# First FFN step waits for its own w1 tiles; x parts and slabs shifted in K and V; four sums of V's weights on GpSimd

### What is the reference?

```python
_kernel_exp = lambda x: jnp.exp(x - jnp.max(x, axis=-1, keepdims=True))
_layernorm  = lambda x: (x - x.mean(-1)) / jnp.sqrt(x.var(-1) + 1e-5)     # kept dims

def attn(x):                                # x: (16, 2048, 1024) f32, 16 heads of 64
    q, k, v = proj(Wq, bq), proj(Wk, bk), proj(Wv, bv)
    q_kern, k_kern = _kernel_exp(q), _kernel_exp(k)
    kv = jnp.einsum('bhsd,bhse->bhde', k_kern, v)
    denom = jnp.einsum('bhqd,bhd->bhq', q_kern, k_kern.sum(2)) + 1e-06
    y = jnp.einsum('bhqd,bhde->bhqe', q_kern, kv) / denom[..., None]
    return y.transpose(0, 2, 1, 3).reshape(b, s, e) @ Wo.T + bo

def quantize(W):
    return jnp.clip(jnp.round(W / (jnp.mean(jnp.abs(W)) + 1e-5)), -1.0, 1.0)

def ffn(x):                                 # W1: (4096, 1024), W2: (1024, 4096)
    return jax.nn.relu(x @ quantize(W1).T + b1) @ quantize(W2).T + b2

x = _layernorm(x + attn(x))
x = _layernorm(x + ffn(x))
```

### What does the change do?

Six edits. (1) `ffn1(0)` waits for two tiles of `w1s` (32) in place of four (64), and step 2 waits for the four. (2) On SyncE, `load_xt(7, 1)` goes ahead of the first two `load_w1`, `turn_lo` of 6 and 1 go ahead of `turn_hi` of 5, and the loads of tiles 2 and 3 wait until tiles 0 and 1 have landed. (3) The low half of operand 5 signals on `d_xs` in place of `d_xl[0]`. (4) The four sums of V's second half of weights (`t1`, `t3`, `t2`, `n4`) move from VectorE, where they stood among the work of m = 2, to GpSimd (`v_sums`), and ScalarE waits for `g_wt` there. (5) Five x parts of piece 2 go ahead of the low halves of V's first weight sums; the first K product of piece 2 waits for four x parts. (6) The slabs are spread over the pieces in another way.

```diff
--- before.py
+++ after.py
@@ -117,10 +117,8 @@
         for slot in range(8):
             if m == 0:
                 n = 2 if slot == 7 else 0
-            elif m == 7:
-                n = 1 if slot < 6 else 0
             else:
-                n = 2 if 2 <= m <= 5 and slot in (3, 7) else 1
+                n = 2 if slot in ((), (), (3,), (3,), (3,), (3,), (0, 1), ())[m] else 1
             got[m, slot] = range(g, g + n)
             g += n
     assert g == NSLAB
@@ -436,7 +434,7 @@
     d_oa, d_ob = mks("d_oa", 2), mks("d_ob", 2)
     d_qt = d_gsl
 
-    g_con, g_qc, g_xt, g_res = mk("g_con"), mk("g_qc"), mk("g_xt"), mk("g_res")
+    g_con, g_wt, g_qc, g_xt, g_res = mk("g_con"), mk("g_wt"), mk("g_qc"), mk("g_xt"), mk("g_res")
 
     t_k, t_x, t_kv, t_gam, t_kst = mk("t_k"), mk("t_x"), mk("t_kv"), mk("t_gam"), mk("t_kst")
     t_kvt, t_m, t_o, d_xh, d_xl, d_xs = mk("t_kvt"), mk("t_m"), mk("t_o"), mks("d_xh", 2), mks("d_xl", 2), mk("d_xs")
@@ -565,9 +563,11 @@
 
         k = x_pos(g, i)
         if g == 0:
+            if i == 5:
+                return xsl[0], d_xs, 48
             return (xtl[0], xtl[1], xsl[0], xsl[1])[k % 4], d_xl[k % 2], 16 * (k // 2 + 1)
         k -= NPROD
-        return xtl[k % 2], d_xl[k % 2], (64, 48)[k % 2] + 16 * (k // 2 + 1)
+        return xtl[k % 2], d_xl[k % 2], 48 + 16 * (k // 2 + 1)
 
     def hi_slots(g):
 
@@ -843,16 +843,17 @@
         turn_lo(0, 3)
         turn_hi(0, 2)
         turn_lo(0, 4)
+        load_xt(NM - 1, 1)
         for r in range(2):
             e.wait_ge(d_qt[r], QT0 + 32 * NM)
         for j in range(2):
             load_w1(j)
+        turn_lo(0, 6)
+        turn_lo(0, 1)
         turn_hi(0, 5)
-        turn_lo(0, 6)
-        load_xt(NM - 1, 1)
-        turn_lo(0, 1)
         turn_lo(0, 2)
         turn_lo(0, 5)
+        e.wait_ge(d_w1[0], 32)
         for j in range(2, 4):
             load_w1(j)
         e.wait_ge(t_o, 2 * NM)
@@ -878,8 +879,8 @@
             if P == 3:
                 for b in range(2):
                     e.wait_ge(d_x1b[b], 16 * NT)
-                    e.wait_ge(d_xl[b], (64, 48)[b])
-                e.wait_ge(d_xs, 32)
+                    e.wait_ge(d_xl[b], 48)
+                e.wait_ge(d_xs, 48)
                 load_w2_slab(0, 0)
                 load_w2_slab(0, 1)
             for k in w2steps[P]:
@@ -972,7 +973,7 @@
             return last
 
         def k_product(m, i):
-            e.wait_ge(v_xl, n_xl(m) + (i + 1 if m == 1 else X_NEED[i]))
+            e.wait_ge(v_xl, n_xl(m) + (i + 1 if m == 1 else max(4, X_NEED[i]) if m == 2 else X_NEED[i]))
             if m == 1 and i < 4:
                 e.wait_ge(v_ke, i + 1)
             elif i == 0:
@@ -1124,7 +1125,9 @@
                 bank = banks[B1_BANK[i]]
                 if i == 0:
                     if g == 0 and j % 4 == 0:
-                        e.wait_ge(d_w1[j // 4], 64)
+                        e.wait_ge(d_w1[j // 4], 32 if P == 0 else 64)
+                    if P == 2:
+                        e.wait_ge(d_w1[0], 64)
                     if P == 0:
                         e.wait_ge(v_qe, 6 * NM)
                     elif P == 1:
@@ -1253,7 +1256,7 @@
             if n in W_RAW:
                 e.wait_ge(*w_landed(w, p, n))
             else:
-                e.wait_ge(v_wt, n_sum(w, p, n))
+                e.wait_ge(*((g_wt, n_sum(w, p, n) - 12) if (w, p) == ("v", 1) else (v_wt, n_sum(w, p, n))))
             if n == "t3":
 
                 e.wait_ge(t_k, 3) if w == "k" else e.wait_ge(t_x, 10)
@@ -1692,17 +1695,12 @@
 
         def w_sum(w, p, n):
 
-            second = w == "v" and p == 1
             if n == "t1":
-                q12 = wagain["q12"] if second else wbuf[w, p, "q12"]
                 e.wait_ge(v_wlo, n_half(w, p, "q12"))
-                if second:
-                    e.wait_ge(d_wvq[1], 32)
-                e.tensor_tensor(wbuf[w, p, "t1"][:], q12[:], wbuf[w, p, "q11"][:], op=OP.subtract).then_inc(v_wt, 1)
+                e.tensor_tensor(wbuf[w, p, "t1"][:], wbuf[w, p, "q12"][:], wbuf[w, p, "q11"][:],
+                                op=OP.subtract).then_inc(v_wt, 1)
             elif n == "t3":
                 e.wait_ge(v_wlo, n_half(w, p, "q22"))
-                if second:
-                    e.wait_ge(d_wvq[3], 32)
                 e.wait_ge(v_wt, n_sum(w, p, "t1"))
                 t = wbuf[w, p, "t3"]
                 e.tensor_tensor(t[:], wbuf[w, p, "t2"][:], t[:], op=OP.subtract).then_inc(v_wt, 1)
@@ -1712,8 +1710,6 @@
                 e.tensor_tensor(t[:], t[:], wbuf[w, p, "t1"][:], op=OP.subtract).then_inc(v_wt, 1)
             else:
                 e.wait_ge(v_wlo, n_half(w, p, "q21"))
-                if second:
-                    e.wait_ge(d_wvq[2], 32)
                 e.wait_ge(v_wt, n_sum(w, p, "t2"))
                 t = wbuf[w, p, "n4"]
                 e.tensor_tensor(t[:], t[:], wbuf[w, p, "t2"][:], op=OP.subtract).then_inc(v_wt, 1)
@@ -2125,6 +2121,8 @@
             e.wait_ge(s_xo, x_pos(g, i) + 1)
             if g:
                 e.wait_ge(sem, n - 16)
+            elif i == 5:
+                e.wait_ge(d_xl[0], 32)
             elif n > 32:
                 e.wait_ge(sem, n - 32)
             e.tensor_tensor(slot[:], src[:].rearrange("p s d -> p (s d)"), hi_slot(g, i)[0][:],
@@ -2379,17 +2377,17 @@
         w_sum("v", 0, "t1")
         w_sum("v", 0, "t3")
         w_sum("v", 0, "t2")
-        w_lo("v", 0, "t1")
-        w_lo("v", 0, "t2")
-        w_sum("v", 0, "n4")
-        x_lo(2, 0)
         x_sum(2, 3)
-        w_lo("v", 0, "n4")
         x_lo(2, 2)
         x_sum(2, 1)
         x_sum(2, 2)
         x_lo(2, 1)
         x_lo(2, 3)
+        w_lo("v", 0, "t1")
+        w_lo("v", 0, "t2")
+        w_sum("v", 0, "n4")
+        x_lo(2, 0)
+        w_lo("v", 0, "n4")
         w_lo("v", 0, "t3")
         x_lo(2, 4)
         e.wait_ge(d_b1o2, 16)
@@ -2400,10 +2398,6 @@
                 v_c12(m - 1)
             x_late(m)
             side(m, 0)
-            if m == 2:
-                w_sum("v", 1, "t1")
-                w_sum("v", 1, "t3")
-                w_sum("v", 1, "t2")
             k_u2(m)
             if m == 2:
                 w_lo("v", 1, "t2")
@@ -2414,7 +2408,6 @@
             k_u3(m)
             if m == 2:
                 w_lo("v", 1, "t1")
-                w_sum("v", 1, "n4")
                 w_lo("v", 1, "n4")
             side(m, 2)
             k_c22(m)
@@ -2654,6 +2647,22 @@
             e.wait_ge(v_ksr, si + 1)
             e.dma_start(out=ksum_hbm[si, :].rearrange("(a b) -> a b", a=8), in_=ksrow[:, :]).then_inc(d_kso, 16)
 
+        def v_sums():
+            t1, t2, t3, n4 = (wbuf["v", 1, n] for n in ("t1", "t2", "t3", "n4"))
+            e.wait_ge(v_wlo, n_half("v", 1, "q12"))
+            e.wait_ge(d_wvq[1], 32)
+            e.tensor_tensor(t1[:], wagain["q12"][:], wbuf["v", 1, "q11"][:], op=OP.subtract).then_inc(g_wt, 1)
+            e.wait_ge(v_wlo, n_half("v", 1, "q22"))
+            e.wait_ge(d_wvq[3], 32)
+            e.wait_ge(g_wt, 1)
+            e.tensor_tensor(t3[:], t2[:], t3[:], op=OP.subtract).then_inc(g_wt, 1)
+            e.wait_ge(g_wt, 2)
+            e.tensor_tensor(t2[:], t2[:], t1[:], op=OP.subtract).then_inc(g_wt, 1)
+            e.wait_ge(v_wlo, n_half("v", 1, "q21"))
+            e.wait_ge(d_wvq[2], 32)
+            e.wait_ge(g_wt, 3)
+            e.tensor_tensor(n4[:], n4[:], t2[:], op=OP.subtract).then_inc(g_wt, 1)
+
         def w1_sums(j):
 
             qo = qout[j % 2]
@@ -2705,6 +2714,7 @@
             e.memset(vp[k][:].rearrange("p (a b) -> p a b", b=VW)[:, :, HD:VW], 1.0).then_inc(g_con, 1)
         e.wait_ge(g_con, 4)
         e.memset(epsc[:], EPS_LN).then_inc(g_con, 1)
+        v_sums()
         for n in range(28):
             c, i = divmod(n, 7)
             e.wait_ge(v_qwl, n + 1)
```

### Where does the old version spend its time?

How to read it: one execution, slowest core, us unless ns; L and a number is a source line. 1 busy time by engine, 2 the same in 40 slices (tenths; PEclk the granted TensorE clock), 3 DMA queues, 4 the chain that set the end, 5 groups by cost and what they waited for, 6 DMA issues and landing times.

```text
span 2886.7 us, 48958 instructions; the slowest of 8 cores (2875.6 to 2886.7 us)
## 1 busy us (share of the span) xinstructions
PE 2831.8 (98%) x17496; PEld 1641.7 (57%) x17496; DVE 2105.7 (73%) x2629; ACT 878.2 (30%) x1495; POOL 471.7 (16%) x410
## 2 busy tenths in 40 slices
PE   8999999999999999998999999999999999999997
PEld 3444444444444444447888888888844444444443
DVE  7866698888988888874666666665567676767673
ACT  4444311104333333344434433433311111111112
POOL 0011123321111111111111111111122121212110
PEclk9999999999999999999999999999999999999999
DMA  6577633356443534378766767666453333333331
GB/s 197 174 232 243 209 100 121 100 181 180 117 117 102 168 95 110 103 156 249 178 194 174 191 191 195 163 190 196 165 183 117 144 119 140 123 136 127 133 130 44
DMA packets 349420, 446.49 MB, mean 155 GB/s; under 512 B 198832, under 2 KB 264384, under 8 KB 339200
## 3 DMA queue, kind: packets, MB, share of 16 engines
q1 hardware_dynamic: 313600, 312.54, 38.8%
q0 software_dynamic: 35584, 130.84, 12.8%
HBM read 270.29 MB, written 126.89 MB: 138 GB/s over the span
## 4 chain that ended last, share of the span: by engine, by line
PE 84%; DVE 5%; DMA 4%; issue 3%; SPq 1%; ACT 1%; DVEq 0%; ACTq 0%; POOL 0%; POOLq 0%
PE p L1151 14%; PE p L1153 14%; PE p L1196 13%; PE p L1197 13%; PE p L967 7%; PE p L969 7%; PE p L970 7%; PE p L1117 1%; PE p L1114 1%; PE p L1112 1%; PE p L1116 1%; PE p L1113 1%; PE p L1115 1%; DMA gsl<-w2r 1%; DMA gsl<-w1r 1%
## 5 line engine op out<-in xcount | busy, mean ns | idle before, releaser
L1151 PE MATMUL p<-boph,w1s 128*128 128x256 bf16 x3584 | 784.3, 273 | 12.8 <-DMA w1s<-w1t 12.7
L1153 PE MATMUL p<-bopl,w1s 128*128 128x256 f16 x3584 | 784.3, 273 | 0.0
L1151 PEld LDWEIGHTS p<-boph,w1s 128*128 128x128 fp8e4 x3584 | 351.1, 98 | 54.6 <-issue 13.5
L1153 PEld LDWEIGHTS p<-bopl,w1s 128*128 128x128 fp8e4 x3584 | 351.1, 98 | 41.0
L1196 PE MATMUL p<-w2b,fS 128*128 128x512 fp8e4 x768 | 291.1, 379 | 1.0 <-DVE rb L2307 1.0
L1197 PE MATMUL p<-w2b,lS 128*128 128x512 fp8e4 x768 | 291.1, 379 | 0.0
L1196 PE MATMUL p<-w2b,fA 128*128 128x512 fp8e4 x512 | 194.0, 379 | 0.0
L1197 PE MATMUL p<-w2b,lA 128*128 128x512 fp8e4 x512 | 194.0, 379 | 0.0
L2163 DVE TENSOR_TENSOR lS<-fS 128x2048 f16<-128x2048 f32 x64 | 174.7, 2729 | 4.8
L2163 DVE TENSOR_TENSOR lA<-fA 128x2048 f16<-128x2048 f32 x48 | 131.2, 2733 | 60.1 <-DMA fA<-hd 60.1
L970 PE MATMUL p<-wqT_,xlo 128*128 128x512 bf16 x448 | 169.8, 379 | 0.0
(11 more groups left out here) (331 smaller groups left out, 5630.0 us busy)
## 6 DMA issues: line engine op xcount, KB each, us to landing
hd<-st POOLq DMA_DIRECT2D x128, 512.0 KB, 6.8
fA<-hd SPq DMA_DIRECT2D x64, 1024.0 KB, 6.8
gsl<-w1r SPq DMA_DIRECT2D x32, 512.0 KB, 4.9
gsl<-w2r SPq DMA_DIRECT2D x32, 512.0 KB, 5.0
wsl<-w1r SPq DMA_DIRECT2D x32, 512.0 KB, 3.9
xt<-xtm SPq DMA_DIRECT2D x32, 512.0 KB, 4.0
x1bd<-x POOLq DMA_DIRECT2D x32, 512.0 KB, 3.7
xq<-x1bd SPq DMA_DIRECT2D x32, 512.0 KB, 10.4
```

The lines of the kernel that those rows point to most:

```text
L1151: e.matmul(bank[:, 0:256], w1s[:, j, i, c, :], boph[g % 2][:, i, c::4, :], start=(not adds and c == 0), stop=False, skip_group_check=adds)
L1153: last = e.matmul(bank[:, 0:256], w1s[:, j, i, c, :], bopl[g % 2][:, i, c::4, :], start=False, stop=(c == 3), skip_group_check=adds)
```

### What were the times without the change?

| | |
|---|---|
| median of 3 runs | 2889.7 us (lowest 2889.33) |
| the profiled execution, its own time | 2888.29 us |
| span of the profiled core (core 7, the slowest) | 2886.7 us; all cores 2875.6 to 2886.7 |
| TensorE matmul busy | 2831.8 us, 98% of the span |
| VectorE busy | 2105.7 us, 73% |
| ScalarE busy | 878.2 us, 30% |
| GpSimd busy | 471.7 us, 16% |
| granted TensorE clock, mean of core 7 | 0.995 |

### Did it help?

Run time went down by 0.57%.

The kernel after took 2872.05 and 2874.53 us, 0.9943 of the time before, 95% interval [0.9919, 0.9967]; that is 16.6 us of 2889.9 (mean of three runs of the kernel before), with an interval of 9.5 to 23.4 us.

A forecast was written before the change was run, and what follows sets the result against it. The prediction took TensorE to bound the kernel, its matmuls filling 98% of the span. From 2889.7 us it took 8 at the border to FFN 1 and 1 in K and V, giving about 2880.5 us, range 2874 to 2887.

The forecast's parts named there:

- The term for K and V: K and V, around piece 2: four sums leave VectorE, about 1 us won, between -3 and +4.
- The border's term: Border to the first FFN step: TensorE's 12.68 us wait for w1s shrinks, about 8 us won, between 5 and 12.
- the low half of operand 5: First FFN step: product 5 needs this half, landing near 1307 us; step 1 starts at about 1309.5 instead of 1318.6.
- the moved slabs: The shifted slabs were counted as nothing.
- 4.1 us of waits for u2v: K and V, around piece 2: TensorE waits little there, 4.1 us in three waits for u2v.
- The prediction's fear: K and V, piece 2: VectorE stalls 5 to 10 us behind GpSimd's V sums, TensorE follows; in the adverse case about 2893 us.

### Why was the prediction right about the direction and too small?

The prediction forecast 9 us less (8 at the border to FFN 1, 1 in K and V), with a range of 3 to 16; measured were 16.6 us on one chip (interval 9.5 to 23.4) and 14 on another. The term for K and V failed: it was put at 1 us and measured about 4.5. The border's term was right in its cause and 2 us short.

**The main cause, and it was the one forecast.** The first FFN step waited for four tiles of `w1s` of which it reads one. With the border edits alone (two-tile wait, new order on SyncE's queue) the kernel took 2880.1 us, 9.6 us less in the mean of the core spans. With all edits but the two-tile wait it took 2885.7, TensorE stood 9.6 us at the border again in place of 2.0, and the stretch from the last matmul of the output projection to the last of FFN 1 was 794.9 us (795.7 before, 785.3 after, mean of eight cores). So the new order of the queue alone gives 0.8 us, and the border's 10 us need the two-tile wait; that wait with the old order was not run.

**The border's size: the wrong holder, and one term left out.** The prediction let the low half of operand 5, the sixth of the seven products, hold step 0 until about 1307 us, 7 us into the former wait. It did not: on core 7 that half was issued at 1294.22 and landed 3.1 us later, at 1297.3, and its product began at 1300.5. What stops step 0 after the change, for 1.3 to 2.9 us, is the low half of operand 2: the stop comes after 16 matmuls on all eight cores, two products of eight, and the transpose that ends it on core 7 was issued at 1292.23 and landed 3.9 us later. That the forecast of 8 us came near the idle time won is thus in part luck. What the prediction had left out is the clock. Before the change, windows of core 7 (columns: us, busy time and instructions of PE, PEld, DVE, ACT, POOL, granted clock, DMA share, GB/s):

```profile
1302.00:1312.00 10.00, 0.00 (x0) 0.00 (x0) 1.05 (x2) 0.00 (x0) 2.86 (x2) 0.53 0.90 236
1312.00:1314.00 2.00, 1.50 (x8) 1.08 (x9) 0.24 (x1) 0.00 (x0) 0.00 (x0) 0.50 1.02 305
1314.00:1316.00 2.00, 2.00 (x11) 1.40 (x10) 0.00 (x0) 1.49 (x3) 0.00 (x0) 0.50 0.98 312
1316.00:1318.00 2.00, 2.00 (x19) 1.72 (x18) 0.97 (x2) 0.11 (x2) 0.00 (x0) 0.94 0.96 282
1318.00:1320.00 2.00, 2.00 (x21) 1.78 (x20) 0.67 (x2) 0.96 (x2) 0.00 (x0) 1.00 0.95 249
```

While TensorE was idle the granted clock fell to 0.50, that is 1.2 GHz, and the first 4 us of FFN 1 ran at it: 11 matmuls in 2 us, later 21. After the change six of the eight cores pass the border without that, four in the trace from the second chip. The same stretch less its idle time was 785.1 us before, 783.3 after and 785.3 with the four-tile wait put back: 1.8 us that come with the idle time but stand in no wait. Idle time alone fell by 8.6 us (10.6 to 2.0), close to the 8 forecast; with the clock it makes 10.4.

**K and V: the step that failed.** The prediction gave them 1 us, counted the moved slabs as nothing and did not price the moved x parts. It also took 4.1 us of waits for u2v as all that TensorE lost near the four sums that left VectorE. Of those waits 3.7 us lie at 200 to 262 us; the sums ran at 106 to 116 us on core 7, where TensorE waited 2.4 us for `kk` (sums of K's block products, which VectorE forms out of PSUM). K and V gave about 4.5 us: the first Q matmul came at 638.2 us (mean of three traces with this K and V) in place of 642.7. Waits account for 3.1 of it in the mean of the cores: 1.3 for `kk`, 0.6 for `xlo` at 85 to 108 us and 1.2 for u2k and u2v. Of the rest, part is again the clock: four cores ran at a mean of 0.91 from 108 to 128 us before, behind the `kk` wait, and none after (two others fell at 60 to 85 us there, where none had before). Three edits make up the gain, and they do not simply add: put back one at a time they cost 2.7 us of Q start (slabs), 1.6 (sums) and 3.9 (x parts), some 8 us in all.

- The slabs. ScalarE, in order, stood for slabs of w2 that had not landed and so made u2k and u2v (the partial products that it copies out of PSUM) late; the prediction had the 4.1 us of u2v waits before it and did not ask why ScalarE was late. With the slabs at their former slots alone put back, the waits for both between 200 and 262 us are 1.5 us in the mean of the cores and up to 4.9 (1.2 and 4.2 before, at most 0.2 after), and Q starts 2.7 us later; 1.2 us of that stand in none of these waits and were not traced.
- The V sums. With these alone back on VectorE, Q starts 1.6 us later, and three cores are at a clock of 0.91 from 108 to 128 us again. The prediction's fear, that VectorE would stand behind the slower sums, came true in part: VectorE stood 2.89 us ahead of 110.55 us, because ScalarE could not begin the high half that it needs until GpSimd had ended the third sum at 109.3 (core 7). But the wait of TensorE for `kk` still fell from 2.4 us to 1.15 in the mean.
- The x parts. With these alone in their former order the mean of the core spans rises by 5.4 us (2867.0 to 2872.4) and Q starts at 642.6, so all that K and V had won is gone: TensorE then waits 3.5 us for `xlo` (the low halves of x) at 85 to 108 us. An `xlo`, a two-input operation of VectorE of 0.69 us, took 2.86 when it was begun 0.2 us after a two-input sum on GpSimd. The sums on GpSimd pay only because the x parts were moved out of their way.

The Trainium skill, "SBUF — State Buffer", section "Who interferes with whom", says: "A DVE instruction with two SBUF inputs contends with a GpSimd instruction that reads SBUF". It calls the shared port pair an exclusive lock, and says that issue order decides who blocks. The trace agrees: the sum began first, at 95.41 us, and the `xlo` begun behind it ended 0.55 us after that sum did. An operation with one input in PSUM beside the same kind of sum took its usual 0.68 us (u2k at 106.98 us on core 7 after, the sum from 106.66 to 109.30).

The two parts measured apart make 14.1 us in the mean of the core spans: 9.6 for the border edits alone, and 4.5 for all edits but the two-tile wait, which hold the 0.8 us of the queue's order too. By the same measure the whole change gives 13.3 us on the second chip, so the parts account for it within a microsecond. The 16.6 us are those of the slowest core on the first chip; the 2.5 us more lie inside that figure's interval and were not traced to anything.

**What stays open.** The shares of the slabs, the sums and the x parts rest on one trace each; repeats of the same K and V differ by up to 1 us in Q start, so the 1.6 us of the sums are the least certain. On SyncE's queue the low half of operand 2, which stops step 0, still stands behind the high half of operand 5 (issued at 1290.18), which is needed later; no run changed that. The wait for `xlo` at 60 to 85 us (1.3 us before, 1.5 and 2.0 after) was touched by no edit.

### What carries over to other kernels?

Ask of each wait that stops the bounding engine which part of what it waits for the next step really reads; a semaphore shared by several loads makes the first user wait for the last of them. Price a stop of TensorE as its idle time plus the slow matmuls behind it, read off the granted clock in the windows that follow. Work moved from VectorE to GpSimd must be priced with what VectorE does in the same microseconds, and a late result of an in-order engine with what stands ahead of it in that engine's queue, a load for another stage included.

### What did the runs show of the hardware that was not expected?

After an idle time of 10 to 13 us the granted clock was 0.50 and about 4 us of matmuls ran at half rate, at a cost of 1.8 us. Stops as short as 2.4 to 2.9 us were followed by half clock on some cores and not on others. In K and V before, the 2.4 us stop for `kk` came on all eight cores, and four of them fell behind it. At the border after the change, core 2 fell after 2.42 us and core 7 after 2.88, with 0.55 and 0.59 in the two stretches shown; the six others, with 1.3 to 2.6 us of idle, kept 1.00, and so did core 5 of the second chip's trace behind 2.83. Core 7 after, columns as in the windows above:

```profile
1294.00:1296.00 2.00, 0.00 (x0) 0.00 (x0) 1.07 (x3) 0.26 (x2) 0.00 (x0) 1.00 1.00 193
1296.00:1298.00 2.00, 1.74 (x9) 1.24 (x10) 0.00 (x0) 0.00 (x0) 0.00 (x0) 0.55 0.64 92
1298.00:1300.00 2.00, 2.00 (x13) 1.44 (x12) 0.51 (x2) 0.00 (x0) 0.00 (x0) 0.59 0.91 285
```

The other surprise was how strictly VectorE and GpSimd took turns on two-input operations: an `xlo` of 0.69 us took 2.86 us beside a sum of 2.53 us.
